# A graph layer that scatters edges into rank planes: the ids split in two parts, other segments, and other bookkeeping in the trailing folds

### What does this kernel compute?

```python
# x (12500, 64); src (400000,) int32 in 0..12499; edge_attr (400000, 32); all float32
seg_sum = segment_sum(edge_attr, src, 12500)
seg_max = where(cnt > 0, segment_max(edge_attr, src, 12500), 0)
cnt = segment_sum(ones, src, 12500)
seg_mean = seg_sum / maximum(cnt, 1)
h = concatenate([seg_sum, seg_max, seg_mean, u[0]], axis=1)      # 97 wide
h = relu(h @ W1 + b1)                                            # 128 wide
out = x + (h @ W2 + b2)                                          # 64 wide
```

### What does the change do?

The first 100 of each partition's 3125 ids are loaded and split alone; the other 3025 are loaded after the first fills and edges, and split after the second chunk has been begun. The weights are queued by ScalarE and not by SyncE, and the memset of the end of `x_sb` (32 by 6272) leaves the front of VectorE's program. The segments are seven and no longer six, the first and the last with 7 ranks and not 8; the third fold begins at chunk 100 and not 95; the ring of positions holds 18 chunks and not 16. In the trailing folds the sums of the two halves go to two PSUM banks, and VectorE adds both after the maxima. The addition of `b2` to `x` no longer stands behind the last indirect DMA but between two trailing folds. TensorE runs five extra matmuls after the last edge has been sent. In the last segment VectorE adds the new sums to `run_sum`, where TensorE had added `run_sum` by a matmul and ScalarE had copied the result back.

```diff
-SEGMENTS = [(4, 8, 1), (13, 14, 1), (66, 39, 3), (27, 22, 2), (11, 13, 1), (4, 8, 1)]
-FOLD_AT = [7, 20, 95]
+SEGMENTS = [(3, 7, 1), (8, 11, 1), (73, 42, 3), (25, 22, 2), (9, 12, 1), (4, 8, 1), (3, 7, 1)]
+FOLD_AT = [6, 20, 100]
-FILL_CHUNKS = 17
+FILL_CHUNKS = 19
+    SOON = 4 * CHUNK
-    RING = 16
+    RING = 18
-    EARLY_END, MIDDLE_END, LATE_END = 4, 12, 18
+    EARLY_END, MIDDLE_END, LATE_END = 3, 11, 20
...
         def _(sp):
-            sp.dma_start(src_i, src_view).then_inc(src_loaded, 16)
+            sp.dma_start(src_i[:, 0:SOON], src_view[:, 0:SOON]).then_inc(src_soon, 16)
...
-            sp.dma_start(w1_sb[:, :], w1[0:CAT, :]).then_inc(weights_loaded, 16)
...
                 for k in range(GROUPS):
                     load_group(q * CHUNKS, 0, k)
+                sp.dma_start(src_i[:, SOON:TILES], src_view[:, SOON:TILES]).then_inc(src_loaded, 16)
...
                 def load_last(f):
-                    if f < 2:
-                        sp.wait_ge(unit_summed, p * 2 + (f % 2 + 1))
+                    sp.wait_ge(unit_summed, p * 2 + (f % 2 + 1))
...
         def _(pe):
                 def fold(pair):
+                    s, p, _, _, _ = pair
                     for h in range(2):
-                        sum_ranks(pair, h, 0, depth[pair[0]])
+                        pe.wait_ge(win_loaded[h], p * 16 + 16)
+                        pe.wait_ge(sum_folded, p * 2 + (h + 1))
+                        for r in range(depth[s]):
+                            last = nc.tensor.matmul(last_sums[h], ident_f[:, :], win[:, h, r, :], start=(r == 0),
+                                                    stop=(r == depth[s] - 1))
+                        last.then_inc(unit_summed, 1)
...
+                def warm_up():
+                    pe.wait_ge(sum_folded, q * (PAIRS * 2) + (pair_base[LAST] * 2 + 2))
+                    pe.wait_ge(edges_sent[GROUPS - 1], q * (CHUNKS * 16 * GROUP) + CHUNKS * 16 * GROUP)
+                    for _ in range(5):
+                        nc.tensor.matmul(misc_ps[:, :], ident_f[:, :], zeros[:, 0:BANK_COLS], start=True, stop=True)
...
                 def sum_last(f):
-                    nc.tensor.matmul(last_sums[h], ident_f[:, :],
-                                     run_sum[:, f * SLOTS:(f + 1) * SLOTS, :].rearrange("p b f -> p (b f)"),
-                                     start=True, stop=False)
                     for r in range(HALF_LAST):
-                        last = nc.tensor.matmul(last_sums[h], ident_f[:, :], paired[:, h, r, :], start=False,
-                                                stop=(r == HALF_LAST - 1))
+                        last = nc.tensor.matmul(last_sums[h], ident_f[:, :], paired[:, h, r, :], start=(r == 0),
+                                                stop=(r == depth[LAST] - HALF_LAST - 1))
+                    for r in range(2 * HALF_LAST, depth[LAST]):
+                        last = nc.tensor.matmul(last_sums[h], ident_f[:, :], win[:, h, r, :], start=False, stop=True)
...
         def _(act):
+            act.dma_start(w1_sb[:, :], w1[0:CAT, :]).then_inc(weights_loaded, 16)
...
+            pair_owners(3, 0, SOON)
...
+                    if n == GROUPS:
+                        pair_owners(q * 5 + 8, SOON, TILES)
...
         def _(dve):
-            nc.vector.memset(x_sb[P - 32:P, :], 0.0).then_inc(x_cleared, 1)
-            dve.wait_ge(src_loaded, 16)
...
+            dve.wait_ge(src_soon, 16)
+            split(0, 0, SOON)
...
                 def concatenate(f):
+                    nc.vector.tensor_tensor(sums, sums, last_sums[h].rearrange("p (b f) -> p b f", f=FEAT), ALU.add)\
+                        .then_inc(sums_added, 1)
...
+                    if n == GROUPS:
+                        dve.wait_ge(src_loaded, q * 16 + 16)
+                        split(q * 5 + 5, SOON, TILES)
...
                 def fold(pair):
                     for h in range(2):
                         raise_pair(pair, h)
-                    add_sums(pair, 0)
                     max_ranks(pair, 0, depth[pair[0]])
-                    add_sums(pair, 1)
+                    for h in range(2):
+                        add_sums(pair, h, last_sums[h])
...
-                run_folds(dve, q, fold)
+                run_folds(dve, q, fold, [FOLDED_EARLY])
                 dve.wait_ge(x_loaded, q * (16 * (len(X_SPANS) + 1)) + 16 * (len(X_SPANS) + 1))
-                dve.wait_ge(edges_sent[GROUPS - 1], q * (CHUNKS * 16 * GROUP) + CHUNKS * 16 * GROUP)
-                nc.vector.tensor_tensor(x_sb[:, :].rearrange("p (b n) -> p b n", n=NODE_OUT),
...
+                nc.vector.tensor_tensor(x_blocks, x_blocks,
+                                        peak_ps[:, 0:NODE_OUT].unsqueeze(1).to_broadcast([P, BLOCKS, NODE_OUT]), ALU.add)\
                     .then_inc(x_biased, 1)
                 dve.wait_ge(x_biased, q + 1)
+                dve.sem_inc(bias_moved, 1)
+                run_folds(dve, q, fold, range(FOLDED_EARLY + 1, LAST))
```

More of the change, by code:

```diff
@@ L92, in build @@
     HALF_LAST = depth[LAST] // 2
-    assert HALF_LAST * 2 == depth[LAST]
     src_view = src.rearrange("(p t) -> p t", p=P)
@@ L184, in build @@
         most_ps = place_ps[0:1, 2 * P:3 * P]
+        src_soon = sem("src_soon")
         src_loaded = sem("src_loaded")
@@ L221, in build @@
         sum_folded = sem("sum_folded")
+        folds_open = sem("folds_open")
         mlp_prep = sem("mlp_prep")
@@ L225, in build @@
         passes_ready = sem("passes_ready")
+        bias_moved = sem("bias_moved")
         x_biased = sem("x_biased")
+        sums_added = sem("sums_added")
         sums_taken = sem("sums_taken")
@@ L339, in load_half, with run_folds @@
                 .then_inc(win_loaded[h], 16)
-        def run_folds(eng, q, fold, begin_fold=None):
-            for of in range(FOLDED_EARLY, LAST):
+        def run_folds(eng, q, fold, folds, begin_fold=None):
+            for of in folds:
                 if begin_fold is not None:
@@ L377, in load_x @@
                 def load_x():
-                    sp.wait_ge(x_cleared, 1)
+                    sp.wait_ge(x_cleared, q + 1)
                     for a, z in X_SPANS:
@@ L595, in _ @@
                 nc.tensor.transpose(most_ps, most_p[:, :], ident_f[:, :]).then_inc(most_turned, 1)
-                run_folds(pe, q, fold)
+                def warm_up():
[3 more added lines that the diff above has]
+                        nc.tensor.matmul(misc_ps[:, :], ident_f[:, :], zeros[:, 0:BANK_COLS], start=True, stop=True)
+                pe.wait_ge(turn_step, q * 2 + 1)
+                pe.sem_inc(folds_open, 1)
+                run_folds(pe, q, fold, range(FOLDED_EARLY, LAST))
+                warm_up()
                 pe.wait_ge(mlp_prep, q * 4 + 4)
-                pe.wait_ge(turn_step, q * 2 + 1)
                 def sum_last(f):
@@ L604, in sum_last @@
                     if f >= 2:
-                        pe.wait_ge(sums_taken, q * HALVES + (f - 1))
-                        pe.wait_ge(means_taken, q * HALVES + (f - 1))
-                    nc.tensor.matmul(last_sums[h], ident_f[:, :],
-                                     run_sum[:, f * SLOTS:(f + 1) * SLOTS, :].rearrange("p b f -> p (b f)"),
-                                     start=True, stop=False)
+                        pe.wait_ge(sums_added, q * HALVES + (f - 1))
                     for r in range(HALF_LAST):
-                        last = nc.tensor.matmul(last_sums[h], ident_f[:, :], paired[:, h, r, :], start=False,
-                                                stop=(r == HALF_LAST - 1))
+                        last = nc.tensor.matmul(last_sums[h], ident_f[:, :], paired[:, h, r, :], start=(r == 0),
+                                                stop=(r == depth[LAST] - HALF_LAST - 1))
+                    for r in range(2 * HALF_LAST, depth[LAST]):
+                        last = nc.tensor.matmul(last_sums[h], ident_f[:, :], win[:, h, r, :], start=False, stop=True)
                     last.then_inc(unit_summed, 1)
@@ L656, in _, with pair_owners @@
             end = end_register(act, "act_end")
-            act.wait_ge(split_done, 3)
-            nc.scalar.activation(owner_2[:, :, 0], owner, ACT.Copy).then_inc(owner_paired, 1)
-            nc.scalar.activation(owner_2[:, :, 1], owner, ACT.Copy, bias=-1.0).then_inc(owner_paired, 1)
+            act.dma_start(w1_sb[:, :], w1[0:CAT, :]).then_inc(weights_loaded, 16)
+            act.dma_start(w1_u[:, :], w1[CAT, :].rearrange("(h o) -> h o", o=1)).then_inc(weights_loaded, 16)
+            act.dma_start(b1_sb[:, :], b1.rearrange("(h o) -> h o", o=1)).then_inc(weights_loaded, 16)
+            act.dma_start(u_sb[:, :], u[0:1, :].to_broadcast([HID, 1])).then_inc(weights_loaded, 16)
+            act.dma_start(w2_sb[:, :], w2[:, :]).then_inc(weights_loaded, 16)
+            act.dma_start(b2_sb[:, :], b2.rearrange("(o n) -> o n", o=1).to_broadcast([P, NODE_OUT]))\
+                .then_inc(weights_loaded, 16)
+            def pair_owners(done, a, z):
```

(75 more changed lines are left out.)

### What does the profiler show before the change?

The page is one execution under the profiler, slowest core; times in us unless marked ns, Lnnn a source line. Parts: engine busy times, 40 slices in busy tenths (PEclk is TensorE's granted clock), DMA queues, the critical chain, the costliest instruction groups (busy, mean ns, idle before and its releaser), DMA issues.

```text
span 4117.0 us, 88431 instructions
## 1 busy us (share of the span) xinstructions
PE 2798.8 (68%) x20072; PEld 2081.4 (51%) x20072; DVE 2813.4 (68%) x10008; ACT 1765.5 (43%) x5718; POOL 3008.4 (73%) x3143
## 2 busy tenths in 40 slices
PE   6576847788888876666666662077777778776267
PEld 4455536655555554444444441066665665565256
DVE  8566748888878864444444441088888998798398
ACT  6433633367777764444444441033434447500003
POOL 5777777777777777777777777777777777777760
PEclk9677878889988975555555555587888888888689
DMA  7999984411111111111111111334434441265354
GB/s 301 343 384 379 343 293 121 120 26 26 27 26 26 27 26 26 26 27 26 26 27 27 26 26 27 84 103 113 112 103 113 117 112 27 76 189 158 108 167 128
DMA packets 501090, 457.51 MB, mean 111 GB/s; under 512 B 154282, under 2 KB 472532, under 8 KB 500692
## 3 DMA queue, kind: packets, MB, share of 16 engines
q1 hardware_dynamic: 227124, 250.46, 18.8%
q10 hardware_dynamic: 173824, 154.15, 12.3%
q0 software_dynamic: 100000, 51.40, 5.5%
HBM read 223.10 MB, written 231.02 MB: 110 GB/s over the span
## 4 chain that ended last, share of the span: by engine, by line
POOL 42%; issue 21%; DVE 16%; DMA 10%; PE 7%; SPq 1%; POOLq 1%; DVEq 1%; ACT 1%; ACTq 0%
POOL sorted_rows L480 42%; DMA position<-ahead 5%; DVE peak_ps L867 5%; DMA sorted_rows<-edges,position 5%; DVE hot_owner L792 3%; DVE picked L800 2%; PE misc_ps L573 2%; PE place_ps L546 2%; PE start_ps L540 1%; DVE hot_block L792 1%; SPq L359 1%; PE hot_t_ps L501 1%; PE place_ps L548 1%; DVE raised L879 1%; DVE rank_f L800 1%
## 5 line engine op out<-in xcount | busy, mean ns | idle before, releaser
L480 POOL DMA_INDIRECT sorted_rows<-edges,position x3125 | 2999.6, 960 | 983.3 <-issue 971.1
L673 ACT ACTIVATE start_sb<-start_ps 98x128 bf16<-98x128 f32 x3125 | 867.4, 278 | 1258.2 <-PE start_ps L540 498.1
L546 PE MATMUL place_ps<-start_sb,lent 98*128 98x128 bf16 x3125 | 809.1, 259 | 623.2 <-DVE rank_f L800 606.9
L800 DVE CUSTOM_DVE_ANT_0 picked<-place_ps,hot_owner 128x128 bf16<-128x128 f32 x3125 | 865.6, 288 | 516.2 <-PE place_ps L548 455.9
L540 PE MATMUL start_ps<-hot_owner,hot_block 128*98 128x128 bf16 x3125 | 891.8, 285 | 427.0 <-ACT start_sb L673 370.5
L540 PEld LDWEIGHTS start_ps<-hot_owner,hot_block 128*98 128x98 bf16 x3125 | 441.6, 141 | 931.2 <-ACT start_sb L673 853.9
L548 PE MATMUL place_ps<-hot_owner,lent 128*128 128x128 bf16 x3125 | 813.9, 260 | 0.0
L573 PE MATMUL misc_ps<-win,ident_f 128*128 128x224 f32 x2688 | 661.0, 407 | 205.5 <-DMA win<-sorted_rows 118.7
L546 PEld LDWEIGHTS place_ps<-start_sb,lent 98*128 98x128 bf16 x3125 | 387.0, 124 | 759.4 <-DVE rank_f L800 743.2
L573 PEld LDWEIGHTS misc_ps<-win,ident_f 128*128 128x128 f32 x2688 | 584.9, 225 | 241.5 <-issue 121.3
L517 PE MATMUL same_ps<-lent 98*128 98x128 bf16 x3125 | 643.8, 263 | 0.0
(11 more groups left out here) (87 smaller groups left out, 1691.5 us busy)
## 6 DMA issues: line engine op xcount, KB each, us to landing
sorted_rows<-zeros SPq DMA_DIRECT2D x110, 1568.0 KB, 17.3
win<-sorted_rows ACTq DMA_DIRECT2D x56, 1456.0 KB
edges<-in_edge_attr SPq DMA_DIRECT2D x625, 80.0 KB
sorted_rows<-edges,position POOLq DMA_INDIRECT x3125
win<-sorted_rows ACTq DMA_DIRECT2D x28, 1232.0 KB
win<-sorted_rows ACTq DMA_DIRECT2D x14, 1568.0 KB
win<-sorted_rows ACTq DMA_DIRECT2D x14, 896.0 KB
win<-sorted_rows SPq DMA_DIRECT2D x14, 896.0 KB
```

The source lines that it names most:

```text
L480: nc.gpsimd.indirect_dma_start(out=rows[:, :], out_offset=bass.IndirectOffsetOnAxis(ap=position[:, t:t + 1], axis=0), in_=edges[:, k, j * ...
L546: nc.tensor.matmul(place_slot(j), hot_block_t[:, slot, j * P:(j + 1) * P], start_sb[:, j, :], start=True, stop=False)
L673: nc.scalar.activation(start_sb[:, j, :], start_ps[0:BLOCKS, 0:P], ACT.Copy)\
L800: nc.vector.tensor_tensor_reduce(out=picked[:, j, :], in0=place_slot(j), in1=hot_owner[:, t, :], scale=1.0, scalar=0.0, op0=ALU.mult, op1= ...
```

### How fast was the old version?

| what | us |
|---|---|
| median of 3 runs (4111.07 to 4115.99) | 4115.52 |
| the profiled execution's own time | 4119.0 |
| span of its trace | 4117.0 |
| GpSimd busy, 3143 instructions | 3008.4 |
| VectorE busy, 10008 instructions | 2813.4 |
| TensorE busy, 20072 matmuls | 2798.8 |
| ScalarE busy, 5718 instructions | 1765.5 |

### What did the forecast say?

GpSimd's gapless indirect DMAs were taken as the bound, so only time before the first and behind the last could change. Minus 8, 3, 6 and 3 sum to minus 20: 4095 us, between 4085 and 4107.

### Faster or slower?

New time over old: 0.9975, so close to no change.

| | before | changed |
|---|---|---|
| median us | 4114.41 (4111.07 to 4115.99, 10 runs) | 4104.01 (4103.44 to 4105.6, 10 runs) |
| ratio | | 0.9975, 95% interval 0.9967 to 0.9983 |
| the profiled execution's own time | 4119.0 | 4104.0 |
| span of its trace | 4117.0 | 4102.0 |

The change makes the kernel faster by 10.4 us, 0.25%. The two profiled executions lie 15 us apart; the one of before was 4.6 us slower than its median, so the traces have to be compared piece by piece and not by their spans.

What follows compares the result with a forecast made beforehand.

Steps and rivals of the forecast that it cites:

- The start: Before the first indirect DMA: 3.1 MB less queued at 420 GB/s, so it starts near 33 us, minus 8 us.
- The deferred split: Split of ids, 11 us of VectorE, falls where ranking leads GpSimd by over a chunk; no cost counted.
- b2 and the last fold out of the way: Behind the last indirect DMA: last segment begins when its first window lands, about 3 us earlier, minus 3.
- One rank less in each half: Steady part of the last segment: minus 0.45 us for each of 14 halves, minus 6 us.
- The extra matmuls: Last segment's slow first halves: spare part of them, minus 3 us, but may delay the first sum.
- The folds in time: Trailing folds end before the last indirect DMA, with about 15 us to spare.
- GpSimd running dry: Rival: split of ids, 42-rank third fold or fills to chunk 20 starve GpSimd 30 us, 4126 us; slower given 0.04.

### Why was the prediction half right?

**What bounds the kernel.** The prediction said that GpSimd's indirect DMAs bound it and that only what lies before the first and behind the last could change the time. The first half holds in both kernels. The second half does not: 7.6 us were lost in between.

**The start, said to be minus 8.** The first indirect DMA starts at 33.6 us instead of 41.2, minus 7.6. The reckoning by bytes at 420 GB/s, one plane of zeros and 1.55 MB of ids less ahead of it, came out, though the engines were that full only up to some us before the first indirect DMA: from 35.0 to 41.2 us the kernel before moved 249 GB/s. With all ids put ahead again it starts at 37.1 us, so 3.5 us of it belong to the ids; the rest, 4.1 us, was not run by itself.

**The deferred split, said to cost nothing. This is the step that failed.** The prediction asked whether ranking would come late by the 11 us that VectorE spends on the other 3025 columns of ids, found it over a chunk ahead, and put the cost at nothing. Ranking was in time. But while those five instructions ran, three of GpSimd's indirect DMAs took 1.96, 3.23 and 5.25 us instead of 0.96, and since nothing between the first and the last has slack, the 7.6 us went straight into the time. This is the main cause of the gap between the 20 us forecast and the 10.4 measured. It was shown in three ways. With the split moved 30 us later the long ones moved with it (2.21, 3.24, 5.25 us) and the time stayed, 4103.55 us. With the same values worked out at that place by instructions that have at most one input in SBUF and another operand in PSUM, no indirect DMA of the whole run was longer than 1.47 us, and the kernel took 4095.91 us, 7.6 less, though VectorE was busy with it for 22.9 us and not 10.8. And extra instructions near 2100 us, where 27 GB/s move, held GpSimd up by 4.6 us (four copies SBUF to SBUF) and 4.7 us (two with both inputs in SBUF), and not at all where one of two inputs came from PSUM, at the same speed. The Trainium skill, page "SBUF — State Buffer", section "Who interferes with whom", says that VectorE and GpSimd share a pair of ports, that copies, casts and tensor_scalar in a 2-port mode take it for the whole instruction, and that one with two inputs in SBUF contends with a GpSimd instruction that reads SBUF. By that rule all five instructions of the split contend, as the positions of an indirect DMA lie in SBUF, and their replacements don't. The runs agree on both: the three long indirect DMAs ended just behind the first, the third and the fifth of the five. The same page of the Trainium skill, in the section "A bandwidth-pool intuition that's wrong (but worth ruling out)", has the blocked side go on some 115 ns after VectorE's end. The trace agrees: the three long ones ended 0.12, 0.10 and 0.12 us after the end of a VectorE instruction (50.90, 54.43 and 59.99 us, against 50.78, 54.33 and 59.87).

The change itself holds a hint: it copies b2 into PSUM before adding it to x in the middle of the run, where a form with both inputs in SBUF would have done the arithmetic as well.

**b2 and the last fold out of the way, said to be minus 3.** The first pairing comes 7.2 us behind the start of the last indirect DMA and no longer 10.4: minus 3.2. With b2 alone put back behind that DMA it was 9.35, so b2 is 2.2 of it and the end of the fold the rest; VectorE now waits for the first window. With b2 put back the second half was 0.8 us longer too, as TensorE's sums then ran at a lower granted clock (0.80 and not 0.97 between 4005 and 4015 us).

**One rank less in each half, said to be minus 6.** A steady half went from 6.84 to 6.43 us, 0.40 less where 0.45 was forecast: 4.4 us over the 11 steady steps, 0.8 in the first two and 0.2 behind the last pairing.

**The extra matmuls, said to be minus 3.** This term was too large. From the first pairing to the third the kernel went from 16.25 to 14.0 us, 2.3 less; 0.8 of that is what two steady steps save. Without the matmuls it was 14.3. So they bring 0.4 us, and they didn't delay the first sum, which started 0.9 us behind the first pairing with them and 1.0 without. The remaining 1.1 is read from the traces and was not run by itself: in the second half VectorE had waited 3.29 us until TensorE had summed with `run_sum` and ScalarE had copied the result, and now it waits 1.81 us for TensorE alone. The prediction had no term for that.

**The folds in time.** The trailing folds ended at 3980.7 us, 6 us before the start of the last indirect DMA, where 15 had been reckoned. The 42 ranks of the third fold and the fills up to chunk 20 did not let GpSimd run dry.

**The sum.** Minus 7.6 at the start, minus 10.2 at the end and plus 7.6 in between give minus 10.2; the medians say minus 10.4. Of the 9.6 us between the forecast gain and the measured one, the hold-up is 7.6; the term of the matmuls was too large by 1.5 even with the 1.1 us counted to it. That 4104 still lay between 4085 and 4107 is luck: nothing in that range had been reckoned for a hold-up of this kind. The rival named for the other side, GpSimd running dry, was the wrong one of its kind: behind its first indirect DMA it never waited for positions; its own instructions got longer.

### What carries over to other kernels?

Where GpSimd's indirect DMAs are the bound, each VectorE instruction that runs beside them has to be asked for its operands and not only for its length: here a cheap 11 us of casts and of one two-input instruction cost 7.6 us, and 23 us with a PSUM operand cost nothing. Such a stall stands in no list of waits; look at the longest duration of the bounding instruction, and at what the neighbour engine ran in that moment. Work that is moved from before the bounding stage into it is only free if it touches nothing that the stage needs: loading the ids apart won 3.5 us and splitting them there lost 7.6.

### What did the runs show of the hardware that was not expected?

The hold-up seems to work in the other direction too; this is read from two traces, and no run moved the memsets. VectorE's small casts at the start, in the changed kernel and beside GpSimd's memsets of `run_sum` and `run_max` (start us, us, engine, line, operation, tiles):

```profile
3.58 6.20 DVE L783 CAST iota_f<-iota_i 128x42 f32<-128x42 int32 x1
...
4.38 2.71 POOL L455 MEMSET run_sum<- 128x3136 f32 x1
7.03 2.71 POOL L456 MEMSET run_max<- 128x3136 f32 x1
```

A cast of 42 columns took 6.20 us and ended at 9.78, when the second memset was over (9.74). It began earlier than in the kernel before, where it took 2.07 us and ended at 9.63, with the second memset over at 9.59, so nothing was won by moving the 5.29 us memset of `x_sb` out of its way.

The ordinary step of the indirect DMAs is no constant. In the middle of the run it was 1.2640 us in the trace of the kernel before and 1.2627 in that of the changed one; on a second chip it was 1.2625 in the trace of the kernel with b2 put back behind the last indirect DMA and 1.2652 in that of the kernel without the extra matmuls, which do not differ in that stage. Over 3124 steps 2.7 ns are 8.4 us. Ten runs of the kernel with b2 put back gave one time of 4105.54 us, which is that of the trace, and nine from 4114.01 to 4115.33. What sets the step was not found, and it is larger than several terms of this study: they were read inside one trace, not from two spans.
